# Earlier loads for node and feature tiles, one PSUM bank for keys and values, a fourth for the aggregation

## The chip, the core and the metric

The kernel runs on one core of a Trainium2 chip. The metric is the device time of one execution in microseconds (us); lower is better. The time given for a kernel is the median of its runs, and the profile is that of one execution.

## What is computed

One layer of a graph transformer over 6250 nodes with 256 features and 100000 edges: a graph attention with four heads, a linear attention with eight heads, and a mixture of eight experts. What matters here:

```python
xn = layernorm(x)                                        # node loop
h = xn @ W; h_l, h_r = (a_l * h).sum(-1), (a_r * h).sum(-1)
e = leaky_relu(h_l[row] + h_r[col], 0.2)                 # one score per edge and head
att = exp(e - segment_max(e, row)) / segment_sum(...)
gnn = segment_sum(att * h[col], row)                     # edge loop
k, v = inst_norm(k), inst_norm(v)                        # over the 64 features of a head
dots = einsum('bhnd,bhne->bhde', k, v)                   # edge loop, 50 tiles of 125 nodes
mix = einsum('bhnd,bhde->bhne', q, dots) / n @ Wout.T + bout
x = x + gnn + mix
x = x + moe(layernorm(x))                                # later stages, untouched
```

## The kernel before, in words

The program runs in stages, one after the other: set-up, `node_loop`, `edge_loop`, `token_loop`, `expert_loop`, `combine`. Within a stage each engine has its own list of instructions, in an order written out by hand, and the engines meet through semaphores. SP (SyncE) issues most transfers, strictly in the order of its list: one that waits holds all that stand behind it.

**Node loop (lines 352 to 563).** 50 tiles of 125 nodes. For each tile VectorE takes mean and variance (`moments`, L442, then `aggregate`, `deviation`), normalises (`normalise`, L457), TensorE transposes the tile (`turn`, L492) and multiplies it by the graph weights (`table`, L500), and ScalarE copies the results out (L538, L548 to L551). Beside this, VectorE sorts the edge keys: up to four sort steps per tile (`sort_step`; a pair step is L437 and L438). After some of them the key matrix is transposed by TensorE (L483) and copied back by ScalarE (L522), a "turn"; the next pair step waits for that. There are 175 sort states, 15 of them turns, so tiles 44 to 49 have none. SP's list per tile: load x of tile i (L383, after `xn_ready` of tile i-3), then the stores of tile i-2: features (L387), table row (L389) and left scores (L390), each after the engine that makes it.

**Edge loop (lines 566 to 1101).** The sorted edges form 832 chunks of 128 edges, in 26 batches of 32. GpSimd gathers a table row for each edge, one indirect transfer per chunk (L707), into a ring of 72 chunks; it waits for `agg_done` before it reuses slots. For a chunk, ScalarE (three of four, four instructions L1065) or VectorE (one of four, L799) multiplies the rows by the edge weights into one of four `rhs` buffers; TensorE sums them per node with a one-hot matmul (L1009, two passes) into one of three PSUM banks; VectorE adds the bank to the accumulator (L881), in the order of the chunks, three steps behind.

Step i of batch m also prepares batch m+1. Steps 2 to 16: left scores, by turned one-hots (L775) and matmuls whose operand is picked by a register load (`left`, L972). Step 19: ScalarE copies the right scores out of the gathered rows (L1042), when all gathers of batch m+1 are in. Steps 20 to 31: the twelve pieces of the segment maximum, with scans on VectorE (L813, L827, L831, L845) that alternate with small transposes on TensorE. Step 31: ScalarE's exponential gives the weights of batch m+1 (L1049). The scan of piece 0 (L813) needs the edge borders of batch m+1: `rf`, `rb`, `ra1`, `rb1`, 16 small transfers per batch (L689 to L692).

The linear attention is spread over the same steps, one node tile u per 16 chunks (`attention(u, n)`, n = chunk mod 16). Before the change: TensorE makes keys at n = 1 in bank `KB` (L947) and values at n = 4 in bank `VB` (L954), and at n = 15 adds the products of keys and values to bank `DB` (L959). ScalarE copies and squares the keys at n = 3 and 4 (L1074, L1078) and the values at n = 6 and 7 (L1081, L1083), and takes a root at n = 10 (L1086). VectorE works at n = 9, 11, 12 and 13 (L781 to L792).

SP's list per batch: the feature tiles 2m and 2m+1 (`features_in`, L667), where tile u waits for the value matmul of tile u-2; then `mh_ready` and `do_ready` of batch m-2; then the 16 small transfers of batch m; then the two `lbc` loads of batch m+1 (`locals_in`, L673). The wait in question:

```python
def features_in(u):
    if u >= 2:
        sp.wait_ge(v_ready, u - 1)
    sp.dma_start(xt[:, u % 2, :, :], g.xnt_d[:, u, :, :]).then_inc(xt_in[u % 2], 16)
```

Of the kernel before, what the change touches and what calls it, by code (L numbers as in the profile page):

```python
# [45 lines left out]
LAG = 3  # L46

# [304 lines left out]
def node_loop(nc, g):  # L352

    with ExitStack() as ctx:
        t = Parts(nc, ctx, "node")
        sb, sem, sems = t.sb, t.sem, t.sems
        xin = sb("xin", [TP, 3, D])
# [7 lines left out]
        x_in = sems("x_in", 3)  # L365
# [11 lines left out]
        @block.sync  # L377
        def _(sp):
            for i in range(NT + 2):
                if i < NT:  # L380
                    if i >= 3:
                        sp.wait_ge(xn_ready, i - 2)
                    sp.dma_start(xin[:, i % 3, :], g.x[i * TP:(i + 1) * TP, :]).then_inc(x_in[i % 3], 16)  # L383
                if i >= 2:
                    o, k = i - 2, i % 2
                    sp.wait_ge(xt_copied, o + 1)
                    sp.dma_start(g.xnt_d[:, o, :, :], xt[:, o % 3, :, :]).then_inc(xt_out[o % 3], 16)  # L387
                    sp.wait_ge(tab_ready, o + 1)
                    sp.dma_start(g.table_d[o * TP:(o + 1) * TP, :], tab[:, k, :]).then_inc(tab_out[k], 16)  # L389
                    sp.dma_start(g.hl_d[o * TP:(o + 1) * TP, :], hlt[:, k, :]).then_inc(hl_out[k], 16)  # L390
            for k in range(2):
                sp.wait_ge(tab_out[k], 16 * (NT // 2))
                sp.wait_ge(hl_out[k], 16 * (NT // 2))
            for k in range(3):
                sp.wait_ge(xt_out[k], 16 * len(range(k, NT, 3)))

        @block.vector
        def _(v):
# [41 lines left out]
            def moments(i):  # L440
                v.wait_ge(x_in[i % 3], 16 * (i // 3 + 1))
                v.bn_stats(stats[:, :], xin[:, i % 3, :]).then_inc(stats_ready, 1)  # L442
# [9 lines left out]
            def normalise(i):  # L452
                k = i % 2
                v.wait_ge(rstd_ready, i + 1)
                if i >= 2:
                    v.wait_ge(xt_ready, i - 1)
                v.tensor_scalar(xn[:, k, :], xin[:, i % 3, :], mv[:, k, 0:1], rstd[:, k:k + 1], ALU.subtract, ALU.mult).then_inc(xn_ready, 1)  # L457
# [108 lines left out]
def edge_loop(nc, g):  # L566


    with ExitStack() as ctx:
# [16 lines left out]
        spare = sb("spare", [128, 1024 + 4 * TW + 1024 + 512])  # L586
# [3 lines left out]
        at = 1024 + 4 * TW  # L590
        dif, f1, f2, b1, mh, x, s, mx = (spare[:, at + n * 128:at + (n + 1) * 128] for n in range(8))
        z = x
        oht = spare[:, at + 1024:at + 1024 + 512].bitcast(BF16).rearrange("p (k n) -> p k n", k=2)
# [25 lines left out]
        xt_in = sems("xt_in", 2)  # L619
# [16 lines left out]
        KB, VB, DB, HB, TR, AB = b[0], b[1], b[2], b[3], b[4], b[5:8]  # L636
# [12 lines left out]
        def _(sp):  # L649
# [61 lines left out]
        def _(v):  # L711
# [58 lines left out]
            def turned_onehots(n):  # L770
                m, q = n // 8, n % 8
                v.wait_ge(lbc_in[q // 4], 16 * (m + 1))
                if n >= 2:
                    v.wait_ge(hl_ready, n - 1)
                v.tensor_scalar(oht[:, n % 2, :], (lbc0, lbc1)[q // 4][:, q % 4 * 512:(q % 4 + 1) * 512], g.cst[:, C_PI:C_PI + 1], None,  # L775
                                ALU.is_equal).then_inc(oht_ready, 1)

            def attention(u, n):
                if n == 9:
                    v.wait_ge(sq_ready, 2 * u + 2)  # L780
                    v.tensor_reduce(var[:, :], sq[:, :].rearrange("p (h f) -> p h f", f=MF), axis=AX.X, op=ALU.add).then_inc(var_ready, 1)  # L781
                elif n == 11:
                    v.wait_ge(kstd_ready, u + 1)
                    v.reciprocal(kvr[:, :], kstd[:, :]).then_inc(kvr_ready, 1)
                elif n == 12:
                    v.wait_ge(kvr_ready, u + 1)
                    v.tensor_tensor(scl[:, :], kvr[:, 0:MH], kvr[:, MH:2 * MH], ALU.mult).then_inc(scl_ready, 1)
                elif n == 13:
                    v.wait_ge(scl_ready, u + 1)
                    v.wait_ge(v_copied, u + 1)  # L790
                    vh = vc[:, :].rearrange("p (h f) -> p h f", f=MF)
                    v.tensor_tensor(vh, vh, bc(scl[:, :].unsqueeze(2), [TP, MH, MF]), ALU.mult).then_inc(vs_ready, 1)  # L792

            def weigh(c):
                m, i = c // BL, c % BL
                if c >= 4:
                    v.wait_ge(agg_done, c - 3)
                v.wait_ge(w_ready, m + 1)
                v.tensor_tensor(rhs[:, c % 4, :].rearrange("p (h f) -> p h f", h=GH), gat[:, c % RING, 0:TW].rearrange("p (h f) -> p h f", h=GH),  # L799
                                bc(w[:, m % 2, :].rearrange("p (h c) -> p h c", h=GH)[:, :, i].unsqueeze(2), [128, GH, HW]), ALU.mult).then_inc(wide_ready, 1)  # L800
# [73 lines left out]
            def add(c, at):  # L874
                v.wait_ge(agg_done, c + 1)
                if c % BL == 0:
                    v.wait_ge(scaled, c // BL + 2)
                else:
                    v.wait_ge(acc_done, c)
                a = g.acc[:, ds(at, 1), :].rearrange("p a f -> p (a f)")  # L880
                v.tensor_tensor(a, a, AB[c % 3][:, 0:TW], ALU.add).then_inc(acc_done, 1)  # L881
# [44 lines left out]
            for q in range(2):  # L926
                v.wait_ge(a_done, q + 1)
                v.tensor_copy(mixA[:, 2 * q:2 * q + 2, :], (KB, VB)[q][:, :].rearrange("p (q c) -> p q c", q=2)).then_inc(a_ready, 1)
# [4 lines left out]
        def _(pe):  # L933
# [6 lines left out]
            def attention(u, n):  # L940
                if n == 1:
                    pe.wait_ge(xt_in[u % 2], 16 * (u // 2 + 1))
                    if u >= 1:
                        pe.wait_ge(k_copied, u)
                        pe.wait_ge(sq_ready, 2 * u - 1)
                    for q in range(2):
                        m = pe.matmul(KB[0:TP, :], xt[:, u % 2, q, :], g.wkvT[:, q, 0:INNER], start=(q == 0), stop=(q == 1))  # L947
                    m.then_inc(k_ready, 1)
                elif n == 4:
                    if u >= 1:  # L950
                        pe.wait_ge(v_copied, u)
                        pe.wait_ge(sq_ready, 2 * u)
                    for q in range(2):
                        m = pe.matmul(VB[0:TP, :], xt[:, u % 2, q, :], g.wkvT[:, q, INNER:2 * INNER], start=(q == 0), stop=(q == 1))  # L954
                    m.then_inc(v_ready, 1)
                elif n == 15:
                    pe.wait_ge(vs_ready, u + 1)
                    for p in range(4):
                        m = pe.matmul(DB[:, p * 128:(p + 1) * 128], vc[:, p * 128:(p + 1) * 128], kc[:, p * 128:(p + 1) * 128],  # L959
                                      start=False, stop=True, skip_group_check=True)  # L960
                    m.then_inc(dt_done, 1)

            def left(n):
# [6 lines left out]
                for j in range(4):  # L970
                    o = ((n % 8) * 4 + j) * 3 * GH
                    m = pe.matmul(HB[:, o:o + 3 * GH], oht[:, n % 2, j * 128:(j + 1) * 128],  # L972
                                  hl3[:, ds(at[j], 1), :].rearrange("p a f -> p (a f)"), start=True, stop=True)
# [27 lines left out]
            def gather_rows(c):  # L1001
# [5 lines left out]
                if c >= 3:  # L1007
                    pe.wait_ge(acc_done, c - 2)
                pe.matmul(AB[c % 3][:, 0:TW], oh[:, (c // 4) % 2, c % 4, :], rhs[:, c % 4, :], start=True, stop=True).then_inc(agg_done, 1)  # L1009

            for m in range(-1, NBAT):
                for i in range(BL):
# [8 lines left out]
                    if m >= 0 and c // 16 < NT:  # L1021
                        attention(c // 16, c % 16)
            gather_rows(NCH - 1)
            pe.wait_ge(dt_ready, 2)
            for q in range(4):
                m = pe.matmul((KB, VB)[q // 2][:, (q % 2) * D:(q % 2 + 1) * D], dT[:, q, :], g.woT[:, q, :], start=True, stop=True)
# [10 lines left out]
        def _(act):  # L1037
# [19 lines left out]
            def weigh(c):  # L1057
                m, i = c // BL, c % BL
                if c >= 4:
                    act.wait_ge(agg_done, c - 3)  # L1060
                if i == 0:
                    act.wait_ge(w_ready, m + 1)
                for h in range(GH):
                    j = h * BL + i
                    ins = act.activation(rhs[:, c % 4, h * HW:(h + 1) * HW], gat[:, c % RING, h * HW:(h + 1) * HW], ACT.Copy,  # L1065
# [3 lines left out]
            def attention(u, n):  # L1069
# [9 lines left out]
                elif n == 6:  # L1079
                    act.wait_ge(v_ready, u + 1)  # L1080
                    act.copy(vc[:, :], VB[0:TP, :]).then_inc(v_copied, 1)  # L1081
                elif n == 7:
                    act.activation(sq[:, INNER:2 * INNER], VB[0:TP, :], ACT.Square).then_inc(sq_ready, 1)  # L1083
                elif n == 10:
# [731 lines left out]
```

## Time and profile before

| | us |
|---|---|
| three runs: median (lowest to highest) | 2929.07 (2926.48 to 2929.36) |
| the profiled execution's own time | 2932.48 |
| its span, first to last instruction | 2930.8 |
| TensorE: matmuls busy, share of the span | 1774.7 (61%) |
| VectorE (DVE) busy | 1567.7 (53%) |
| ScalarE (ACT) busy | 1049.4 (36%) |
| GpSimd (POOL) busy | 1132.8 (39%) |
| mean granted TensorE clock, as a share of full speed | 0.723 |

PE is TensorE's matmul side and PEld its weight loads. A line of a timeline has the start in us, the duration in us, the engine, the source line and operation, what it writes and reads, and in brackets how long the engine idled before it and what ended that. A row of grouped instructions has the count and the shortest, median and longest duration in ns, or the busy time and the idle time before them.

### The profile page before, as it was taken

How to read it: one execution, taken by the hardware profiler on the slowest of the kernel's cores; microseconds unless marked ns; L12 is line 12 of the kernel's file. 1: busy time of each engine (PE TensorE's matmuls, PEld its weight loads, DVE VectorE, ACT ScalarE, POOL GpSimd, SP SyncE). 2: the span in 40 equal slices, each digit the busy share in tenths (PEclk: the TensorE clock that was granted, in tenths of full speed). 3: DMA queues.
4: the chain of work that ended last, by engine and by line, in shares of the span. 5: the costliest groups of instructions: out<-in, count | busy, mean ns of one | idle time of the engine just before them, and what ended most of it. 6: DMA issues, size and time to landing. Idle time of an engine off the chain costs nothing. (4 is left out here: it accounts for less than half of the span.)

```text
span 2930.8 us, 39716 instructions
## 1 busy us (share of the span) xinstructions
PE 1774.7 (61%) x7294; PEld 1169.7 (40%) x7295; DVE 1567.7 (53%) x4382; ACT 1049.4 (36%) x3473; POOL 1132.8 (39%) x1169
## 2 busy tenths in 40 slices
PE   4234333167677677677677677574334329999980
PEld 3122222134444344444444344342333316666650
DVE  6655553455565565555555555462556525555543
ACT  0111111056556556556556566461111102222210
POOL 0000000677556556565556566400134343333330
PEclk8555555567777777777778777687665559999995
DMA  2111111544434434433434333606443432222218
GB/s 58 37 42 43 42 38 46 141 126 124 116 96 109 112 98 107 112 103 105 112 100 113 111 104 108 101 9 192 149 124 117 122 106 64 65 61 65 65 51 350
DMA packets 179041, 289.05 MB, mean 99 GB/s; under 512 B 51415, under 2 KB 129108, under 8 KB 178631
## 3 DMA queue, kind: packets, MB, share of 16 engines
q0 software_dynamic: 63040, 147.33, 19.2%
q1 hardware_dynamic: 108007, 125.25, 14.1%
q10 hardware_dynamic: 7840, 14.79, 1.5%
q8 instruction: 51, 0.84, 0.1%
q14 instruction: 103, 0.84, 0.1%
HBM read 225.39 MB, written 61.76 MB: 98 GB/s over the span
## 5 line engine op out<-in xcount | busy, mean ns | idle before, releaser
L707 POOL DMA_INDIRECT all_store<-table_d,mix_colidx x832 | 829.6, 997 | 1082.7 <-DVE mix_colidx L715 527.9
L1065 ACT ACTIVATE edge_spare<-all_store,edge_w 128x65 f32<-128x65 f32 x2496 | 637.3, 338 | 232.6 <-PE bank L1009 230.2
L1009 PE MATMUL bank<-edge_spare 128*128 128x260 f32 x1664 | 635.9, 511 | 33.9 <-DVE acc_acc L881 31.1
L881 DVE TENSOR_TENSOR acc_acc<-acc_acc,bank 128x260 f32 x832 | 346.6, 417 | 318.3 <-PE bank L1009 266.9
L1009 PEld LDWEIGHTS bank<-edge_spare 128*128 128x128 f32 x1664 | 367.6, 246 | 160.4 <-issue 116.5
L1195 POOL DMA_INDIRECT xs_d<-token_xf,token_posi x100 | 126.0, 1260 | 335.7 <-issue 225.1
L1544 POOL DMA_INDIRECT ys_d<-expert_y,expert_goali x106 | 106.0, 1000 | 287.5 <-DVE expert_y L1658 283.0
L1572 PE MATMUL bank<-all_store,expert_xsT 128*128 x424 | 203.8, 603 | 2.4 <-ACT expert_xsT L1611 1.2
L1586 PE MATMUL bank<-all_store,expert_hT 128*128 x848 | 200.7, 380 | 0.7 <-DVE expert_hT L1643 0.7
L492 PE MATMUL bank<-all_cst,node_xn 125*128 125x125 f32 x100 | 33.7, 440 | 259.8 <-DVE node_xn L457 259.8
L972 PE MATMUL bank<-edge_hl,edge_spare 128*128 x832 | 94.3, 178 | 140.7 <-issue 137.3
L1638 DVE TENSOR_TENSOR expert_hb<-bank,expert_b1bc 128x512 f32<-128x512 f32 x106 | 73.3, 692 | 183.3 <-issue 111.4
L972 PEld LDWEIGHTS bank<-edge_hl,edge_spare 128*128 128x128 bf16 x832 | 72.0, 99 | 222.0 <-issue 199.2
L1586 PEld LDWEIGHTS bank<-all_store,expert_hT 128*128 128x128 f32 x848 | 153.1, 191 | 17.2 <-issue 1.1
L813 DVE TENSOR_TENSOR_SCAN edge_spare<-edge_rf,bank 128x128 f32<-128x128 f32 x26 | 10.9, 421 | 249.0 <-DMA edge_rb<-rb_d 247.8
L767 DVE TENSOR_TENSOR edge_spare<-all_cst,edge_local 128x512 f32<-128x512 f32 x208 | 142.5, 686 | 0.0
L1611 ACT COPY expert_xsT<-bank 128x256 f32<-128x256 f32 x106 | 39.4, 372 | 282.7 <-PE bank L1565 282.7
L492 PEld LDWEIGHTS bank<-all_cst,node_xn 125*128 125x128 f32 x100 | 15.4, 207 | 290.5 <-DVE node_xn L457 290.2
L1252 PE MATMUL bank<-all_mixP,token_xTs 128*125 128x256 f32 x100 | 45.0, 544 | 136.9 <-DMA token_xTs<-xnt_d 87.3
L983 PE MATMUL bank<-all_cst,edge_spare 128*1 128x128 f32 x26 | 9.6, 369 | 193.1 <-DVE edge_spare L813 193.1
L442 DVE BATCH_NORM_STATS2 node_stats<-node_xin 125x6 f32<-125x256 f32 x50 | 21.4, 427 | 191.8 <-DMA node_xin<-in_x 191.8
L500 PE MATMUL bank<-node_wa,node_xt 128*125 128x264 f32 x200 | 105.6, 683 | 22.9 <-ACT node_xt L538 22.9
(268 smaller groups left out, 2946.5 us busy)
## 6 DMA issues: line engine op xcount, KB each, us to landing
expert_xs<-xs_d SPq DMA_DIRECT2D x106, 128.0 KB
all_store<-table_d,mix_colidx POOLq DMA_INDIRECT x832
mix_sort<-lrow_d SPq DMA_DIRECT2D x26, 512.0 KB, 4.0
edge_lbc<-lrow_d SPq DMA_DIRECT2D x26, 512.0 KB, 4.9
all_store<-in_L_ffn_W ACTq DMA_DIRECT2D x16, 512.0 KB, 10.5
table_d<-node_tab SPq DMA_DIRECT2D x50, 128.9 KB
sums_d<-acc_acc SPq DMA_DIRECT2D x1, 6370.0 KB, 20.9
token_sums<-sums_d SPq DMA_DIRECT2D x10, 634.8 KB
```

The source lines that it names most:

```text
L500: m = pe.matmul(HB[i % 2][0:TP, 0:D + 2 * GH], xt[:, i % 3, q, :], g.wa[:, q, :], start=(q == 0), stop=(q == 1))
L707: pool.indirect_dma_start(gat[:, c % RING, :], None, g.table_d, bass.IndirectOffsetOnAxis(ap=g.colidx[:, c:c + 1], axis=0)).then_inc(gathe ...
L767: v.tensor_tensor(oh[:, n % 2, :, :], bc(g.iota.unsqueeze(1), [128, 4, 128]), bc(local[:, 4 * n:4 * n + 4].unsqueeze(2), [128, 4, 128]), A ...
L881: v.tensor_tensor(a, a, AB[c % 3][:, 0:TW], ALU.add).then_inc(acc_done, 1)
L972: m = pe.matmul(HB[:, o:o + 3 * GH], oht[:, n % 2, j * 128:(j + 1) * 128], hl3[:, ds(at[j], 1), :].rearrange("p a f -> p (a f)"), start=Tr ...
L1009: pe.matmul(AB[c % 3][:, 0:TW], oh[:, (c // 4) % 2, c % 4, :], rhs[:, c % 4, :], start=True, stop=True).then_inc(agg_done, 1)
L1065: ins = act.activation(rhs[:, c % 4, h * HW:(h + 1) * HW], gat[:, c % RING, h * HW:(h + 1) * HW], ACT.Copy, scale=w[:, m % 2, j:j + 1])
L1195: pool.indirect_dma_start(g.xs_d, bass.IndirectOffsetOnAxis(ap=posi[:, k, s, c:c + 1], axis=0), xf[:, k, c, :], None).then_inc(sent[k], 16)
L1544: pool.indirect_dma_start(g.ys_d, bass.IndirectOffsetOnAxis(ap=goali[:, k, 0:1], axis=0), y[:, k, :], None).then_inc(y_out[k], 16)
L1572: u = pe.matmul(HB[k][:, :], xsT[:, k, q, :], g.w1s[:, ds(e, 1), q, :].rearrange("p a f -> p (a f)"), start=(q == 0), stop=(q == 1))
L1586: u = pe.matmul(YB[k][:, 0:D], hT[:, k, q * 128:(q + 1) * 128], g.w2s[:, ds(e, 1), q, :].rearrange("p a f -> p (a f)"), start=(q == 0), st ...
L1638: v.tensor_tensor(hb[:, k, :], HB[k][:, :], b1bc[:, ds(e, 1), :].rearrange("p a f -> p (a f)"), ALU.add).then_inc(hb_ready, 1)
```

## The change

The node loop holds six x tiles instead of three and loads four tiles ahead. The edge loop holds four feature tiles instead of two, six `rhs` buffers instead of four and three turned one-hots instead of two. Keys and values share bank `KB`; the freed bank makes the aggregation's fourth. Values move from n = 4 to n = 6, behind ScalarE's copy and square of the keys, their copy and square to n = 8 and 9; the product matmuls move from n = 15 to n = 2 of the next tile; ScalarE's root and VectorE's attention steps move one step later. At the end of the stage, bank `TR` takes the place of `VB`.

```diff
+AHEAD = 6
 def node_loop(nc, g):
-        xin = sb("xin", [TP, 3, D])
+        xin = sb("xin", [TP, AHEAD, D])
...
         def _(sp):
+            def tile_in(i):
+                if i >= AHEAD:
+                    sp.wait_ge(xn_ready, i - AHEAD + 1)
+                sp.dma_start(xin[:, i % AHEAD, :], g.x[i * TP:(i + 1) * TP, :]).then_inc(x_in[i % AHEAD], 16)
+            for i in range(AHEAD - 2):
+                tile_in(i)
             for i in range(NT + 2):
-                if i < NT:
-                    if i >= 3:
-                        sp.wait_ge(xn_ready, i - 2)
-                    sp.dma_start(xin[:, i % 3, :], g.x[i * TP:(i + 1) * TP, :]).then_inc(x_in[i % 3], 16)
+                if i + AHEAD - 2 < NT:
+                    tile_in(i + AHEAD - 2)
...
 def edge_loop(nc, g):
-        xt = sb("xt", [128, 2, 2, TP])
+        xt = sb("xt", [128, 4, 2, TP])
-        rhs = spare[:, 1024:1024 + 4 * TW].rearrange("p (k f) -> p k f", k=4)
+        rhs = spare[:, 1024:1024 + 6 * TW].rearrange("p (k f) -> p k f", k=6)
...
-        KB, VB, DB, HB, TR, AB = b[0], b[1], b[2], b[3], b[4], b[5:8]
+        KB, DB, HB, TR, AB = b[0], b[1], b[2], b[3], b[4:8]
...
             def features_in(u):
-                if u >= 2:
-                    sp.wait_ge(v_ready, u - 1)
-                sp.dma_start(xt[:, u % 2, :, :], g.xnt_d[:, u, :, :]).then_inc(xt_in[u % 2], 16)
+                if u >= 4:
+                    sp.wait_ge(v_ready, u - 3)
+                sp.dma_start(xt[:, u % 4, :, :], g.xnt_d[:, u, :, :]).then_inc(xt_in[u % 4], 16)
...
             def turned_onehots(n):
-                if n >= 2:
-                    v.wait_ge(hl_ready, n - 1)
+                if n >= 3:
+                    v.wait_ge(hl_ready, n - 2)
...
             def weigh(c):
-                if c >= 4:
-                    v.wait_ge(agg_done, c - 3)
+                if c >= 6:
+                    v.wait_ge(agg_done, c - 5)
...
         def _(pe):
             def attention(u, n):
                 if n == 1:
-                    pe.wait_ge(xt_in[u % 2], 16 * (u // 2 + 1))
-                    if u >= 1:
-                        pe.wait_ge(k_copied, u)
-                        pe.wait_ge(sq_ready, 2 * u - 1)
+                    pe.wait_ge(xt_in[u % 4], 16 * (u // 4 + 1))
+                    if u >= 1:
+                        pe.wait_ge(v_copied, u)
+                        pe.wait_ge(sq_ready, 2 * u)
...
-                elif n == 4:
-                    if u >= 1:
-                        pe.wait_ge(v_copied, u)
-                        pe.wait_ge(sq_ready, 2 * u)
+                elif n == 6:
+                    pe.wait_ge(k_copied, u + 1)
+                    pe.wait_ge(sq_ready, 2 * u + 1)
...
-                elif n == 15:
-                    pe.wait_ge(vs_ready, u + 1)
+                elif n == 2 and u >= 1:
+                    pe.wait_ge(vs_ready, u)
...
             def gather_rows(c):
-                if c >= 3:
-                    pe.wait_ge(acc_done, c - 2)
-                pe.matmul(AB[c % 3][:, 0:TW], oh[:, (c // 4) % 2, c % 4, :], rhs[:, c % 4, :], start=True, stop=True).then_inc(agg_done, 1)
+                if c >= 4:
+                    pe.wait_ge(acc_done, c - 3)
+                pe.matmul(AB[c % 4][:, 0:TW], oh[:, (c // 4) % 2, c % 4, :], rhs[:, c % 6, :], start=True, stop=True).then_inc(agg_done, 1)
```

## Rows read from the trace of the kernel before

**Rows 1.** Page, part 2: TensorE's busy tenths in 40 slices of the span.

```profile
PE   4234333167677677677677677574334329999980
```

**Rows 2.** Busy us (xcount) of PE, PEld, DVE, ACT, POOL; clock, DMA share, GB/s.

```profile
64.00:474.00 410.00, 143.36 (x370) 86.35 (x370) 234.77 (x496) 61.53 (x241) 0.00 (x0) 0.52 0.15 41
594.00:1999.00 1405.00, 991.11 (x3466) 620.12 (x3466) 797.86 (x2223) 818.42 (x2882) 776.87 (x791) 0.75 0.39 102
```

**Rows 3.** Line L1049, the weights: durations, first and last start.

```profile
L1049 ACT ACTIVATE edge_w<-edge_spare x26: 309/309/311, 594.0 to 1961.8; 128x128 f32<-128x128 f32 x26
```

**Rows 4.** Line L813: what ended its engine's idling, us in all, times.

```profile
  DMA edge_rb<-rb_d: 247.8, 24
```

**Rows 5.** Timeline of batch 10 around step 20.

```profile
1172.94 0.59 ACT L1074 COPY edge_kc<-bank 125x512 f32<-125x512 f32 x1 [3.35 <-PE bank L947]
...
1174.17 1.88 PE L954 MATMUL bank<-mix_wkvT,edge_xt 128*125 128x512 f32 x4
...
1176.08 0.33 SPq L667 DMA_DIRECT2D edge_xt<-xnt_d  x1
...
1183.51 0.42 DVE L813 TENSOR_TENSOR_SCAN edge_spare<-edge_rf,bank 128x128 f32<-128x128 f32 x1 [9.58 <-DMA edge_rb<-rb_d]
```

**Rows 6.** Busy times: hole and rest of batch 10, two parts of batch 24.

```profile
1173.90:1183.50 9.60, 2.59 (x9) 1.14 (x7) 0.03 (x1) 4.91 (x18) 5.62 (x6) 0.85 0.48 133
1183.50:1198.00 14.50, 10.45 (x23) 5.76 (x24) 11.77 (x39) 6.71 (x22) 4.50 (x5) 0.50 0.34 106
1916.60:1945.00 28.40, 23.24 (x105) 15.35 (x104) 18.34 (x49) 19.64 (x70) 0.00 (x0) 0.92 0.00 1
1945.00:1961.80 16.80, 11.59 (x34) 6.64 (x33) 12.60 (x40) 11.88 (x42) 0.00 (x0) 0.71 0.00 0
```

**Rows 7.** Line L707, the gathers: durations; idling until the next is issued.

```profile
L707 POOL DMA_INDIRECT all_store<-table_d,mix_colidx x832: 940/946/13782, 528.9 to 1912.3; - x167
...
  issue: 225.6, 738
```

**Rows 8.** Waits of VectorE, 64 to 474 us: total us, times, longest.

```profile
DVE node_stats L442 <- DMA node_xin<-in_x: 155.8, 42, 6.0
DVE mix_sort L437 <- ACT mix_sort L522: 17.7, 7, 3.1
```

**Rows 9.** Waits of VectorE, 474 to 523 us.

```profile
DVE node_stats L442 <- DMA node_xin<-in_x: 36.0, 6, 7.6
```

**Rows 10.** Timeline of two late tiles of the node loop.

```profile
485.08 0.43 DVE L442 BATCH_NORM_STATS2 node_stats<-node_xin 125x6 f32<-125x256 f32 x1 [7.59 <-DMA node_xin<-in_x]
...
488.47 0.38 SPq L383 DMA_DIRECT2D node_xin<-in_x  x1
...
492.37 0.43 DVE L442 BATCH_NORM_STATS2 node_stats<-node_xin 125x6 f32<-125x256 f32 x1 [6.15 <-DMA node_xin<-in_x]
```

**Rows 11.** Timeline of TensorE at the node loop's end.

```profile
516.58 2.12 PE L500 MATMUL bank<-node_wa,node_xt 128*125 128x264 f32 x4 [0.46 <-ACT node_xt L538]
...
519.58 2.12 PE L500 MATMUL bank<-node_wa,node_xt 128*125 128x264 f32 x4 [0.46 <-ACT node_xt L538]
```

**Rows 12.** Lines L1074 and L1078, copy and square of the keys.

```profile
L1074 ACT COPY edge_kc<-bank x50: 585/585/613, 600.2 to 1944.5; 125x512 f32<-125x512 f32 x50
L1078 ACT ACTIVATE edge_sq<-bank x50: 572/577/580, 601.6 to 1946.0; 125x512 f32<-125x512 f32 x50
```

**Rows 13.** Timeline of batch 24.

```profile
1916.96 1.07 ACT L1065 ACTIVATE edge_spare<-all_store,edge_w 128x65 f32<-128x65 f32 x4
...
1939.67 1.92 PE L959 MATMUL bank<-edge_kc,edge_vc 125*128 125x128 f32 x8
...
1948.22 0.28 DVE L817 COPY edge_row<-bank 1x128 f32<-1x128 f32 x1 [1.48 <-PE bank L983]
```

**Rows 14.** Page, part 5: TensorE's aggregation matmuls.

```profile
L1009 PE MATMUL bank<-edge_spare 128*128 128x260 f32 x1664 | 635.9, 511 | 33.9 <-DVE acc_acc L881 31.1
```

**Rows 15.** Timeline of ScalarE in the first batch.

```profile
624.77 0.41 ACT L1042 COPY edge_hrc<-all_store 128x128 f32<-128x128 f32 x1 [7.58 <-DMA all_store<-table_d,mix_colidx]
```

More of the change, by code:

```diff
@@ L953, in attention @@
                     for q in range(2):
-                        m = pe.matmul(VB[0:TP, :], xt[:, u % 2, q, :], g.wkvT[:, q, INNER:2 * INNER], start=(q == 0), stop=(q == 1))
+                        m = pe.matmul(KB[0:TP, :], xt[:, u % 4, q, :], g.wkvT[:, q, 0:INNER], start=(q == 0), stop=(q == 1))
+                    m.then_inc(k_ready, 1)
+                elif n == 6:
+                    pe.wait_ge(k_copied, u + 1)
+                    pe.wait_ge(sq_ready, 2 * u + 1)
+                    for q in range(2):
+                        m = pe.matmul(KB[0:TP, :], xt[:, u % 4, q, :], g.wkvT[:, q, INNER:2 * INNER], start=(q == 0), stop=(q == 1))
                     m.then_inc(v_ready, 1)
-                elif n == 15:
-                    pe.wait_ge(vs_ready, u + 1)
+                elif n == 2 and u >= 1:
+                    pe.wait_ge(vs_ready, u)
                     for p in range(4):
@@ L971, in left @@
                     o = ((n % 8) * 4 + j) * 3 * GH
-                    m = pe.matmul(HB[:, o:o + 3 * GH], oht[:, n % 2, j * 128:(j + 1) * 128],
+                    m = pe.matmul(HB[:, o:o + 3 * GH], oht[:, n % 3, j * 128:(j + 1) * 128],
                                   hl3[:, ds(at[j], 1), :].rearrange("p a f -> p (a f)"), start=True, stop=True)
@@ L1020, in _ @@
                             piece(m + 1, i - 20)
-                    if m >= 0 and c // 16 < NT:
+                    if m >= 0 and (c // 16 < NT or c == 16 * NT + 2):
                         attention(c // 16, c % 16)
@@ L1025, in _ @@
             for q in range(4):
-                m = pe.matmul((KB, VB)[q // 2][:, (q % 2) * D:(q % 2 + 1) * D], dT[:, q, :], g.woT[:, q, :], start=True, stop=True)
+                m = pe.matmul((KB, TR)[q // 2][:, (q % 2) * D:(q % 2 + 1) * D], dT[:, q, :], g.woT[:, q, :], start=True, stop=True)
                 if q % 2:
@@ L1078, in attention @@
                     act.activation(sq[:, 0:INNER], KB[0:TP, :], ACT.Square).then_inc(sq_ready, 1)
-                elif n == 6:
+                elif n == 8:
                     act.wait_ge(v_ready, u + 1)
[L1081 to L1084, printed above, removed]
+                    act.copy(vc[:, :], KB[0:TP, :]).then_inc(v_copied, 1)
+                elif n == 9:
+                    act.activation(sq[:, INNER:2 * INNER], KB[0:TP, :], ACT.Square).then_inc(sq_ready, 1)
+                elif n == 11:
                     act.wait_ge(var_ready, u + 1)
```

41 lines of the change are left out of this document (19 added, 22 removed).

## The prediction, written before the changed kernel was timed

> **What bounds the kernel now.** I began with TensorE's busy tenths over the span [rows 1]: it is full only in the last stage, so the two stages that the change touches may be bound by waits. The sums by stretch [rows 2] give their size: the sort and node tiles run from 64 us on, the edge batches from 594 to 1999 us; what follows until 2931 us is not touched. The rest is read stage by stage.
>
> *Edge batches.* The weights of a batch (L1049) come 26 times, first at 594.0 and last at 1961.8 us [rows 3]: 25 periods of 1367.8 / 25 = 54.7 us. VectorE's scan L813 waits for a small DMA, 247.8 us in 24 batches [rows 4]. The timeline of one batch shows why [rows 5]: the value matmul of step 20 (L954) begins at 1174.17 us, and only when it is done does SP get past `features_in` (L667 issued at 1176.08). Behind that on SP stand the 16 loads of `rf`, `rb`, `ra1` and `rb1`, and the scan starts at 1183.51, after 9.58 us of idling. These loads are small; they are late because SP, in order, first waits for a feature buffer. In the hole TensorE does 2.59 us of work in 9.6, and behind it the granted clock is 0.50, the 1.2 GHz level [rows 6].
>
> What would bind without the hole is seen in two places. Of a mean period with batch 10's hole, 54.7 - 9.6 = 45.1 us are left. In batch 24, whose next scan waits for nothing, the period is 1961.8 - 1916.6 = 45.2 us: 28.4 us in which TensorE is 23.2 us busy at clock 0.92, then 16.8 us in which VectorE is 12.6 us busy [rows 6]. A floor under both is GpSimd: 0.946 us a gather and 225.6 / 738 = 0.31 us to issue it [rows 7], 32 x 1.25 = 40.2 us a batch.
>
> *Node loop.* VectorE waits for x tiles 155.8 us up to 474 us [rows 8] and 36.0 us after it [rows 9]. One tile shows the cycle [rows 10]: L442 of a tile at 485.08, the next load issued at 488.47, when the stores of an older tile are out, and its L442 at 492.37.
>
> **The change part by part.**
>
> *Node loads.* A load goes out four tiles ahead instead of one. SP makes the same four issues per tile, and the new wait (`xn_ready` of tile i-2) stands before waits on later steps of that same tile, so nothing is queued longer. Both sums of x waits go, but something else is late next. The 410 us up to 474 hold 234.8 of VectorE's work [rows 2], 155.8 for x, 17.7 for turns of the sort [rows 8] and 1.7 unexplained. Of 15 sort turns only seven show a wait, 2.5 us each; the others lie under an x wait. With that cover gone each shows its own, and in some slots the table matmuls of a tile (2.12 us [rows 11]) or its transposes stand ahead of the turn on TensorE. I take 2.9 us for 14 turns, 41 us in place of 17.7. New: 234.8 + 1.7 + 41 = 277.5, a gain of 132. Tiles 44 to 49 have no sort step and take 7.3 us each now [rows 10]; then table matmuls, transposes and copies alternate, as the last tiles do 3.0 us apart (516.58 to 519.58 [rows 11]): 5 x 4.3 = 22 less. The first load has nothing to hide under and still costs 3 us. **Node loop: 132 + 22 - 3 = 151 us.** Bounds: 192 if the turns stay covered, 125 if each costs 4.8 us.
>
> *Feature tiles four deep.* `features_in(u)` now waits for the value matmul of tile u-4, so a batch's small loads go out after step 22 of the loop pass before the one that needs them: 30 steps of 45.2 / 32 = 1.4 us ahead, where they needed 7.4 us (1176.08 to 1183.51). Before them on SP stand only `mh_ready` and `lbc` loads of older batches. The 247.8 us go.
>
> *Keys and values in one bank.* The value matmul moves from step 4 to 6 and must wait for ScalarE's copy (0.585 us) and square (0.577 us) of the keys [rows 12]. No row shows that wait. Its lower end is nothing: five steps of 1.4 us lie between the two matmuls, and ScalarE needs copy, one weighted chunk (1.07 us [rows 13]) and square, 2.2 us. Its upper end is these 2.2 us for each of 50 tiles. I take nothing, which the five steps are nearest to. The Trainium skill, PSUM — Partial Sum Buffer, section Summary: rules for kernel authors, says to let a running matmul write another bank than the one being read, which speaks against this edit; with the full 2.2 us the sum would be 50 x 2.2 = 111 us later, and no run here shows it yet. The move has a gain too: at step 20 the value matmul stands ahead of a transposition for which VectorE idles 1.48 us (L817 [rows 13]); at step 22 VectorE has two scans to do before TensorE is next needed. It can hardly lose, since step 23 asks TensorE for no piece.
>
> *Products at step 2.* The eight passes of L959 leave step 15 for step 2 of the next tile, and ScalarE's key copy stands behind them. TensorE's work per batch is the same. ScalarE, being ahead, already idles 3.35 us at that copy [rows 5]; now it idles longer and is then at most a step ahead. The price lies between 0 and 1.92 us (the slower of the two sets in batch 24 [rows 13]) per tile; I take 0.3, nearer to 0, since that idling is spare time.
>
> *More buffers.* Six weighted buffers let ScalarE run further ahead, which it already is. A fourth bank takes away L1009's waits on L881, 31.1 us in all [rows 14], or 1.2 a batch; a third turned one-hot is of that kind. VectorE still adds in chunk order, so I count 0 and keep the 1.2 for the range.
>
> Sum per batch: 45.2 - 1.4 (the value matmul's place) + 0.6 (two tiles) = **44.4 us**. The first batch is longer: its right scores wait for gathers until 624.77 us [rows 15], and from there one step and the 16.8 us of batch 24's second part follow: 624.8 + 0.4 + 16.8 - 594.0 = 48 us. The stretch becomes 48 + 24 x 44.4 = 1114 us against 1367.8: **254 us less.** The last batch (37 us) and all later stages stay.
>
> Total 151 + 254 = 405 us. The profiled execution took 2932.48 us, its span 2930.8; 2932.5 - 405 = 2527.5. The median of the runs is 3.4 us below that execution: **2524 us.** A difference of 0.2%, 5.9 us, is about what a measurement of this kernel can tell from none.
>
> **The rivals.**
>
> *Gathers bind.* If the wider buffers close TensorE's and VectorE's gaps, the batch falls to GpSimd's 40.2 us: 24 x 4.2 = 101 us less, 2423 us. For it: TensorE and VectorE are each idle for some 10 us of batch 24. Against: batch 24 ran with nearly every gather done and still needed 45.2 us. Chance 0.07.
>
> *The shared bank is not hidden.* ScalarE, held at the key copy until the products are done, has no lead, and the value matmul waits for its square: 111 us more, 2635 us. The rule of the Trainium skill named above is this case. For it: between steps 19 and 27 ScalarE has 2.3 us of copies and squares and six chunks, 6.4 us, to do in some 11 us, besides a root. Against: the five steps between the matmuls. Chance 0.13.
>
> *The small loads stay late.* If `lbc` or `mh_ready` on SP held them as long as the feature buffer did, the edge change would not do what it says and only the node loop would gain: 2524 + 248 = 2772 us. Against: both come from the loop pass before. Chance 0.05.
>
> *Slower.* Keys, products and values block one another in the one bank, so that TensorE stops in every tile for whole rounds of ScalarE. It decides from 405 / 50 = 8.1 us per tile. Two rounds of copy, square and one chunk are 4.5 us, and with two more chunks 6.6; at 10 us, it would be 2524 + 500 = 3024 us. Chance 0.02.
>
> **How the numbers follow.** My forecast has 0.73; its own range is 2450 to 2610 us, from periods of 43 to 47 us (34 less, 62 more) and the node loop's bounds. Taking in the shared-bank case, and leaving out the gathers, the late loads and the slower case (0.14 together) with thin tails of my own, the range is 2450 to 2640 us. Faster 0.97, the same 0.01, slower 0.02.
>
> **What would show it.** Right: L813 and L442 without DMA waits; x loads issued several tiles early; `rf` loads issued half a pass before their scan; periods of L1049 of 44 to 45 us; a granted clock above 0.8 in the batches; sort waits on L522 of some 40 us. Wrong: periods over 47 us with L954 or L1009 waiting for ScalarE (shared bank), or near 40 with GpSimd never held by L1009 (gathers); a scan that still waits for a DMA; or sort turns of 5 us and more in the place of the x waits.

## The result and the profile after

The changed kernel takes **2615.0 us** (median of four runs, 2609.3 to 2616.5) against 2929.2 us for the kernel before, timed beside it: a ratio of 0.8925, interval 0.891 to 0.894. The forecast was 2524 us with a range of 2450 to 2640. The direction was right and the range holds, but 91 us of the gain did not come. The profiled span fell from 2930.8 to 2612.5 us, 318.3 us less where 405 were forecast.

First the sizes of the stages. These are four lines of the kernel after: the weights (now L1053) with their first and last start, what the scan (now L818) idled for, and the first step of a node tile (now L447) with what it idled for.

```profile
L1053 ACT ACTIVATE edge_w<-edge_spare x26: 309/309/310, 437.1 to 1648.2; 128x128 f32<-128x128 f32 x26
...
  PE bank L984: 38.9, 26
...
L447 DVE BATCH_NORM_STATS2 node_stats<-node_xin x50: 418/420/428, 64.8 to 351.4; 125x6 f32<-125x256 f32 x50
...
  DMA node_xin<-in_x: 3.3, 1
```

The first weights start at 437.1 us where they started at 594.0 [rows 3]: 156.9 us less ahead of the batches. The 25 periods take 1211.1 us where they took 1367.8: 156.7 less. Behind the last weights 964.3 us are left of the span where 969.0 were: 4.7 less. The three make up the 318.3. Both kinds of DMA wait are gone: the scan waits only for its transposition, 1.5 us a time, in place of 247.8 us for small loads [rows 4], and the x tiles cost one wait of 3.3 us in place of 155.8 and 36.0 [rows 8, 9]. A part of the x waits came back as turns of the sort, as VectorE's waits from 60 to 365 us show (total us, times, longest):

```profile
DVE mix_sort L442 <- ACT mix_sort L527: 40.8, 14, 4.7
```

So what is missing is in the batches: **48.44 us a period** (1211.1 / 25) in place of the forecast's 44.4. Page, part 2, TensorE's tenths and its granted clock, and the busy times of the whole stretch of batches:

```profile
PE   4455543777777777777777778624334299999970
...
PEclk9556556788888788888888888866666599999985
```

```profile
437.10:1648.20 1211.10, 933.58 (x3390) 561.48 (x3390) 789.35 (x2170) 783.59 (x2784) 798.58 (x791) 0.84 0.45 118
```

The holes are gone from the tenths and the mean clock rose from 0.75 [rows 2] to 0.84, and TensorE's work takes 933.6 us where the same 25 periods of the kernel before had 967.8; 277.5 us of idling are left. The groups of lines in this stretch (busy us, mean ns of one, idle before) say which work is slow, and TensorE's waits say what it stands behind:

```profile
L1013 PE MATMUL bank<-edge_spare 128*128 128x260 f32 x1598 | 545.1, 462 | 72.6 <-ACT edge_spare L1069 57.7 <-DVE acc_acc L886 13.3
...
L958 PE MATMUL bank<-mix_wkvT,edge_xt 128*125 128x512 f32 x200 | 145.0, 865 | 0.0
...
L952 PE MATMUL bank<-mix_wkvT,edge_xt 128*125 128x512 f32 x200 | 132.1, 797 | 0.0
...
L1078 ACT COPY edge_kc<-bank 125x512 f32<-125x512 f32 x50 | 29.3, 586 | 227.5 <-PE bank L963 225.1 <-PE bank L952 2.3
```

```profile
PE bank L1013 <- ACT edge_spare L1069: 57.7, 91, 1.1
```

The value matmuls (L958) take 145.0 us, the key matmuls (L952) 132.1; the same work took 99.6 and 99.0 us in the kernel before. The aggregation went the other way, from 614.3 us (L1009) to 545.1. These are the groups of the batches before:

```profile
L1009 PE MATMUL bank<-edge_spare 128*128 128x260 f32 x1596 | 614.3, 515 | 21.7 <-DVE acc_acc L881 19.0 <-ACT edge_spare L1065 0.5
...
L954 PE MATMUL bank<-mix_wkvT,edge_xt 128*125 128x512 f32 x200 | 99.6, 622 | 0.0
...
L947 PE MATMUL bank<-mix_wkvT,edge_xt 128*125 128x512 f32 x200 | 99.0, 618 | 0.0
```

The aggregation (L1013) waits 57.7 us for ScalarE's weighted chunks. ScalarE's key copy (L1078) idles 225.1 us behind the products (L963), 4.7 us a time. And the value matmul itself has no idle time before it. One tile of batch 14 in the timeline (start, us, line, operation, idle before and what ended it):

```profile
1120.20 2.50 PE L952 MATMUL bank<-mix_wkvT,edge_xt 128*125 128x512 f32 x4
...
1123.08 1.14 PE L963 MATMUL bank<-edge_kc,edge_vc 125*128 125x128 f32 x8
...
1124.05 1.04 PE L1013 MATMUL bank<-edge_spare 128*128 128x260 f32 x4
1124.31 0.58 ACT L1078 COPY edge_kc<-bank 125x512 f32<-125x512 f32 x1 [3.81 <-PE bank L963]
...
1124.79 1.07 ACT L1069 ACTIVATE edge_spare<-all_store,edge_w 128x65 f32<-128x65 f32 x4
...
1125.91 0.30 PEld L1013 LDWEIGHTS bank<-edge_spare 128*128 128x128 f32 x2 [0.82 <-ACT edge_spare L1069]
...
1127.35 0.70 PE L1013 MATMUL bank<-edge_spare 128*128 128x260 f32 x2 [0.73 <-ACT edge_spare L1069]
...
1129.50 3.75 PE L958 MATMUL bank<-mix_wkvT,edge_xt 128*125 128x512 f32 x4
```

ScalarE stands idle 3.81 us until the products are done, then copies, weighs chunk 4, squares and weighs chunk 5. TensorE, with nothing long to do meanwhile, waits for chunk 4 and again for chunk 5, and the value matmul behind them takes 3.75 us where one took 1.88 [rows 5]. The busy times of these three pieces show the granted clock (the third figure from the end):

```profile
1123.00:1125.90 2.90, 2.18 (x21) 1.87 (x19) 1.78 (x6) 1.59 (x6) 1.90 (x3) 1.00 0.36 96
1125.90:1129.50 3.60, 1.93 (x8) 1.04 (x9) 2.19 (x6) 3.31 (x13) 2.94 (x3) 0.83 0.76 236
1129.50:1133.25 3.75, 3.75 (x6) 1.66 (x6) 0.00 (x0) 0.00 (x0) 0.94 (x1) 0.50 0.34 94
```

It is 1.00 in the first piece, 0.83 in the second, which holds the waits for the chunks, and 0.50, the 1.2 GHz level, for the whole value matmul. This is not so in every tile: 28 of the 50 value matmuls take 3.4 to 3.75 us, the other 22 take 1.95 to 1.98. The next tile of the same batch waits for both chunks too, and its value matmul runs at full clock:

```profile
1151.98 0.71 PE L1013 MATMUL bank<-edge_spare 128*128 128x260 f32 x2 [0.70 <-ACT edge_spare L1069]
...
1153.42 0.71 PE L1013 MATMUL bank<-edge_spare 128*128 128x260 f32 x2 [0.62 <-ACT edge_spare L1069]
...
1154.40 1.98 PE L958 MATMUL bank<-mix_wkvT,edge_xt 128*125 128x512 f32 x4
```

```profile
1151.00:1154.40 3.40, 1.95 (x8) 0.81 (x7) 2.31 (x9) 3.40 (x14) 1.89 (x2) 1.00 0.30 84
1154.40:1156.38 1.98, 1.98 (x6) 1.02 (x6) 0.75 (x3) 0.88 (x4) 1.62 (x2) 1.00 0.43 100
```

So a wait ahead of it does not by itself make a value matmul slow. What decides it from tile to tile is not shown.

### The profile page after: what moved, and what is told of

Same layout as the page of the kernel before. It is cut to its first block and busy times, and to the rows that moved or that the text cites. A ratio compares the mean times of both kernels' runs of the same rounds, so it can differ in the third digit from the quotient of the medians.

```text
span 2612.5 us, 39716 instructions
## 1 busy us (share of the span) xinstructions
PE 1734.4 (66%) x7294; PEld 1123.0 (43%) x7295; DVE 1579.1 (60%) x4382; ACT 1037.7 (40%) x3473; POOL 1154.3 (44%) x1169
## 5 line engine op out<-in xcount | busy, mean ns | idle before, releaser
L712 POOL DMA_INDIRECT all_store<-table_d,mix_colidx x832 | 852.2, 1024 | 746.2 <-DVE mix_colidx L720 370.0
L1069 ACT ACTIVATE edge_spare<-all_store,edge_w 128x65 f32<-128x65 f32 x2496 | 629.1, 338 | 6.4 <-PE bank L1013 4.0
L1013 PE MATMUL bank<-edge_spare 128*128 128x260 f32 x1664 | 567.9, 463 | 80.5 <-ACT edge_spare L1069 59.1
L1013 PEld LDWEIGHTS bank<-edge_spare 128*128 128x128 f32 x1664 | 333.1, 223 | 234.3 <-ACT edge_spare L1069 123.6
L958 PE MATMUL bank<-mix_wkvT,edge_xt 128*125 128x512 f32 x200 | 145.0, 865 | 0.0
L952 PE MATMUL bank<-mix_wkvT,edge_xt 128*125 128x512 f32 x200 | 132.1, 797 | 0.0
L442 DVE TENSOR_TENSOR mix_sort<-mix_sort 128x512 f32<-128x512 f32 x153 | 104.5, 683 | 42.3 <-ACT mix_sort L527 40.8
L1078 ACT COPY edge_kc<-bank 125x512 f32<-125x512 f32 x50 | 29.3, 586 | 227.5 <-PE bank L963 225.1
```

The lines of the kernel that those rows point to most:

```text
L712: pool.indirect_dma_start(gat[:, c % RING, :], None, g.table_d, bass.IndirectOffsetOnAxis(ap=g.colidx[:, c:c + 1], axis=0)).then_inc(gathe ...
L952: m = pe.matmul(KB[0:TP, :], xt[:, u % 4, q, :], g.wkvT[:, q, 0:INNER], start=(q == 0), stop=(q == 1))
L958: m = pe.matmul(KB[0:TP, :], xt[:, u % 4, q, :], g.wkvT[:, q, INNER:2 * INNER], start=(q == 0), stop=(q == 1))
L1013: pe.matmul(AB[c % 4][:, 0:TW], oh[:, (c // 4) % 2, c % 4, :], rhs[:, c % 6, :], start=True, stop=True).then_inc(agg_done, 1)
L1069: ins = act.activation(rhs[:, c % 6, h * HW:(h + 1) * HW], gat[:, c % RING, h * HW:(h + 1) * HW], ACT.Copy, scale=w[:, m % 2, j:j + 1])
```

## The experiments

Three readings stood against each other at first. **P**: the products in front of the key copy take ScalarE's lead, and TensorE pays. **B**: the shared bank makes keys, products and values wait on one another. **L**: batch 24, from which the forecast took its period, flattered it, and the loads alone would give no more. Each ratio is to the kernel before, timed beside it, with its interval in brackets; a period is 1/25 of the time from the first to the last weights in one profiled execution. Executions of one kernel lie some 10 us apart here (18 in one case, named below), so periods that differ by less than 0.4 us are not told apart.

**The loads alone** (the kernel before, six x tiles, four feature tiles), and each kind by itself.

```diff
-        xin = sb("xin", [TP, 3, D])
+        xin = sb("xin", [TP, AHEAD, D])
...
-        xt = sb("xt", [128, 2, 2, TP])
+        xt = sb("xt", [128, 4, 2, TP])
...
-                if u >= 2:
-                    sp.wait_ge(v_ready, u - 1)
+                if u >= 4:
+                    sp.wait_ge(v_ready, u - 3)
```

> The kernel before with the two earlier loads alone (x tiles four ahead, four feature tiles); keys and values keep their own banks, products stay at step 15, three aggregation banks. Theory P (the products at step 2 take ScalarE's lead) and theory B (the shared bank makes the value matmul wait): neither is in this kernel, so the period of the weights comes to about 45 us, as in the last full batch of the kernel before, and the time to about 2615 - 25 x 3.4 = 2530 us. Theory L (batch 24 of the kernel before flattered the period because no gathers ran in it): 48 us and about 2605 us.

> The kernel before with the x tiles four ahead alone. By the sum of the prediction 151 us less than before, 2778 us; if the sort turns are covered, up to 192 less, 2737 us; the sort waits on ScalarE's copy grow from 17.7 to about 41 us.

> The kernel before with four feature tiles alone. The scan's waits for the small loads, 247.8 us, go; the period falls from 54.7 to about 45.7 us as with both loads, so 225 us less than before, 2700 us. If the two loads help each other (the gathers start later against the batches), the period is 47 us or more, 2735 us.

Both loads: 2550.2 us, 0.8723 [0.8681, 0.8765], period 45.74. The x tiles alone: 2771.9 us, 0.9481 [0.9444, 0.9518], 151.1 us less. The feature tiles alone: 2700.5 us, 0.9237 [0.921, 0.9264], 222.5 us less, period 45.46. The two add up (373.5 against 372.9), and the periods stand 0.3 to 0.5 above the 45.2 of batch 24. L falls. And the kernel after, which has more edits, is *slower* than the loads alone, by 59 us if the two ratios are compared (0.8925 and 0.8723): the other edits cost that much.

**A second buffer for the key copies**, added to the kernel after, so that the copy needn't wait for the products of the tile before.

```diff
-        kc, vc, sq = sb("kc", [TP, INNER]), sb("vc", [TP, INNER]), sb("sq", [TP, 2 * INNER])
+        kc, vc, sq = sb("kc", [TP, 2, INNER]), sb("vc", [TP, INNER]), sb("sq", [TP, 2 * INNER])
...
-                    if u >= 1:
-                        act.wait_ge(dt_done, u)
-                    act.copy(kc[:, :], KB[0:TP, :]).then_inc(k_copied, 1)
+                    if u >= 2:
+                        act.wait_ge(dt_done, u - 1)
+                    act.copy(kc[:, u % 2, :], KB[0:TP, :]).then_inc(k_copied, 1)
```

> The changed kernel with two buffers for the copied keys, so that ScalarE's key copy no longer waits for the product matmuls of the tile before. Theory P: the idling of ScalarE at the key copy falls from 4.7 to under 3 us a tile, TensorE's waits for weighted chunks go, the period falls from 48.4 to about 45 us, the time to about 2530 us. Theory B: key copy earlier, but the value matmul still waits in the one bank: 48 us, 2605 to 2615 us.

> The changed kernel with two key buffers once more, timed for an interval: 2515 us, 0.860 of the kernel before, against 0.8925 of the changed kernel.

2515.2 us, 0.8604 [0.8558, 0.8649], period 44.43; timed a second time, 2513.5 us, 0.8602 [0.8584, 0.8619], period 44.38. That is the forecast's period and, within 11 us, its time. Timeline of the same place, then TensorE's waits and the busy times over the batches:

```profile
1061.51 0.58 ACT L1078 COPY edge_kc<-bank 125x512 f32<-125x512 f32 x1 [2.40 <-PE bank L952]
...
1061.85 1.14 PE L963 MATMUL bank<-edge_kc,edge_vc 125*128 125x128 f32 x8
...
1066.69 1.95 PE L958 MATMUL bank<-mix_wkvT,edge_xt 128*125 128x512 f32 x4
```

```profile
PE bank L1013 <- ACT edge_spare L1069: 3.3, 5, 1.1
```

```profile
431.70:1542.60 1110.90, 882.96 (x3390) 546.24 (x3390) 790.97 (x2171) 783.99 (x2785) 796.00 (x791) 0.85 0.48 128
```

The copy starts as soon as the keys are there and runs beside the products. TensorE's wait for chunks falls from 57.7 to 3.3 us. Of the 100.2 us between the two stretches of batches, 50.6 are TensorE's busy time (933.58 - 882.96) and the other 49.6 its idling.

**Banks of their own** for keys and values, with three aggregation banks, in the kernel after and in the one with two key buffers.

```diff
-        KB, DB, HB, TR, AB = b[0], b[1], b[2], b[3], b[4:8]
+        KB, VB, DB, HB, TR, AB = b[0], b[1], b[2], b[3], b[4], b[5:8]
```

> The changed kernel with a bank each for keys and values again, and three aggregation banks; products stay at step 2. Theory B: the period falls to about 45 us, the time to about 2530 us. Theory P: the key copy still idles 4.7 us a tile, period 48 to 49 us, time 2610 to 2630 us.

> Two key buffers and own banks for keys and values, so three aggregation banks: against the kernel with two key buffers this prices the shared bank against the fourth aggregation bank. Theory P (all that was lost lay in the key copy's wait): period 44.4 us as there, give or take 1, time 2515 us, give or take 25. Theory B (the shared bank costs something once the key copy is free): 1 to 2 us a period less, 2465 to 2490 us.

2607.6 us, 0.892 [0.8877, 0.8962], period 48.28 beside 48.44; and 2518.2 us, 0.8613 [0.8581, 0.8646], period 44.72 beside 44.43. Neither time can be told from its partner's. The key copy still idles behind the products (223.4 us, L964 in this kernel). B falls, and the fourth aggregation bank shows no gain either.

```profile
  PE bank L964: 223.4, 48
```

**The wider buffers**: six weighted buffers and three turned one-hots added to the loads alone, and taken from the kernel with two key buffers.

```diff
-                if c >= 4:
-                    act.wait_ge(agg_done, c - 3)
+                if c >= 6:
+                    act.wait_ge(agg_done, c - 5)
```

> The kernel before with the earlier loads, six weighted buffers and three turned one-hots, the attention as before. If the wider buffers are worth nothing, as I counted them: the same as with the loads alone, within 10 us. If they let ScalarE cover the key copy: 1 us a period, 25 us less.

> Two key buffers, but four weighted buffers and two turned one-hots as before the change. If the wider buffers are worth nothing: 44.4 us a period, 2515 us. If ScalarE needs them to get over the key copy and the value copy: 45 to 46 us, 2530 to 2555 us.

2542.5 us, 0.8697 [0.8647, 0.8747], period 45.48 in place of 45.74; and 2515.0 us, 0.8602 [0.8577, 0.8627], period 44.53 in place of 44.43. Neither difference can be told from none: the buffers show no worth.

**The products back at step 15**, in the kernel after, with its one key buffer.

```diff
-                elif n == 2 and u >= 1:
-                    pe.wait_ge(vs_ready, u)
+                elif n == 15:
+                    pe.wait_ge(vs_ready, u + 1)
```

> The changed kernel, one key buffer, with the products back at step 15 of their own tile; values stay at step 6, so VectorE scales them at step 14 and TensorE meets it one step later. Theory P: ScalarE's key copy waits only for the key matmul again, under 3.5 us a tile; the loss there goes, but TensorE now waits for VectorE's scaling, which no run has shown (0 to 1.5 us a tile): period 44.5 to 47.5 us, 2515 to 2590 us. If the place of the products is not what costs: 48.4 us, 2610 us.

2592.3 us, 0.8866 [0.8825, 0.8908], period 47.18. The two runs took 2583.4 and 2601.2 us, and the period is that of the faster. Nothing holds the key copy now but the keys, the products (L963) never wait for VectorE's scaling, and still at most 1.3 of the 4 us a batch come back. TensorE goes on waiting for chunks, and the value matmuls stay slow (137.3 us):

```profile
PE bank L1013 <- ACT edge_spare L1069: 38.4, 74, 1.1
```

So P, as it stood, was not the whole of it: something else that the change had moved was in play. The value matmul had left step 4, which is the step ahead of chunks 4 and 5.

**The products alone at step 2**: both loads, the wider buffers, own banks, values at step 4 as in the kernel before; with one key buffer and with two.

```diff
-                elif n == 15:
-                    pe.wait_ge(vs_ready, u + 1)
+                elif n == 2 and u >= 1:
+                    pe.wait_ge(vs_ready, u)
```

> The kernel before with both kinds of loads ahead, six weighted buffers and three turned one-hots (2542.47 us, period 45.48), and of the other edits the products' move to step 2 alone: values stay at step 4, keys and values keep their own banks, one key buffer. Read as the place of the products alone (they stand ahead of the key copy, whatever comes behind): the loss of some 4 us a batch is here too, period 48 to 49.5, 2605 to 2645 us. Read as each edit's own price, added up (from products at step 15 to step 2 the period went from 47.18 to 48.44 with the values at step 6): period 46.7, about 2573 us. Read as TensorE having nothing long between the key matmul and the weighted chunks 4 and 5 while ScalarE copies and squares the keys: with the values at step 4 it has the value matmul there, so little is lost: period 45 to 46, 2530 to 2557 us, and TensorE waits under 10 us in all for ScalarE's chunks.

> The same with a second buffer for the key copies, so that the copy does not wait for the products: values at step 4, products at step 2. Set against the kernel after with the second key buffer (values at step 6, 2513.5 us, period 44.38) it gives the worth of the values' place. If the values' move is worth the forecast's 1.4 us a batch on its own: period 45.8, about 2549 us. If the products beside the key copy bring the gain and the values' place brings nothing: period 44.4, about 2514 us.

One buffer: 2555.2 us, 0.8732 [0.8718, 0.8747], period 45.93. Two: 2533.0 us, 0.8645 [0.8629, 0.8661], period 45.36. With one buffer, ScalarE's wait at the key copy is nearly as long as in the kernel after (209.7 against 225.1 us), and the trace gives 0.45 us a batch as its cost (the times of the two kernels, 0.8732 and 0.8697, have intervals that overlap). What ScalarE waited for over the batches, then one tile in the timeline:

```profile
ACT edge_kc L1079 <- PE bank L964: 209.7, 48, 7.5
```

```profile
1015.54 1.06 PE L964 MATMUL bank<-edge_kc,edge_vc 125*128 125x128 f32 x8
...
1016.43 1.04 PE L1014 MATMUL bank<-edge_spare 128*128 128x260 f32 x4
1016.68 0.59 ACT L1079 COPY edge_kc<-bank 125x512 f32<-125x512 f32 x1 [6.90 <-PE bank L964]
1017.17 1.07 ACT L1070 ACTIVATE edge_spare<-all_store,edge_w 128x65 f32<-128x65 f32 x4
1017.42 1.88 PE L959 MATMUL bank<-mix_wkvT,edge_xt 128*125 128x512 f32 x4
...
1019.13 0.60 PE L1014 MATMUL bank<-edge_spare 128*128 128x260 f32 x2
...
1019.72 0.71 PE L1014 MATMUL bank<-edge_spare 128*128 128x260 f32 x2
```

The order up to the copy is that of batch 14 above, but the value matmul now fills the time in which ScalarE copies, weighs and squares. It takes 1.88 us, and the chunks are there when it ends. The aggregation's group on the page has 0.8 us of waiting for ScalarE in all:

```profile
L1014 PE MATMUL bank<-edge_spare 128*128 128x260 f32 x1664 | 604.5, 488 | 42.7 <-DVE acc_acc L886 40.6 <-issue 1.2 <-ACT edge_spare L1070 0.8
```

The closest pair for the values' place is the kernel just shown (values at step 4) and the kernel after with own banks (values at step 6). The busy times over the batches are, first with the values at step 6 and then at step 4:

```profile
431.90:1638.90 1207.00, 945.85 (x3390) 564.21 (x3390) 788.09 (x2169) 783.95 (x2784) 802.51 (x791) 0.83 0.44 118
```

```profile
435.00:1583.20 1148.20, 917.78 (x3388) 569.82 (x3389) 781.88 (x2169) 778.43 (x2785) 774.53 (x791) 0.81 0.47 124
```

TensorE's wait for chunks, with the values at step 6:

```profile
PE bank L1014 <- ACT edge_spare L1070: 57.8, 89, 1.1
```

Of the 58.8 us between them, 28.1 are TensorE's busy time and 30.7 its idling. Its waits for chunks differ by more, 57.0 us, so some of its other waits are shorter with the values at step 6. The two kernels differ in more than the value matmul: ScalarE's copy and square of the values, its root and VectorE's attention steps stand one or two steps later too. No run moved these apart.

All periods together (us a batch; values at step 4 were run with own banks only):

| | values at step 4 | values at step 6, own banks | values at step 6, one bank |
|---|---|---|---|
| products at step 15 | 45.48 | not run | 47.18 |
| products at step 2, one key buffer | 45.93 | 48.28 | **48.44** (the change) |
| products at step 2, two key buffers | 45.36 | 44.72 | 44.43, 44.38 |

## Why the prediction was right, and where it was wrong

**The range: it holds by luck.** The forecast's own range ended at 2610 us. The measured 2615.0 lies inside 2450 to 2640 only because the shared-bank case was taken in, and the cause of that case did not act.

**Node loads: right.** 151 us were forecast; the x tiles alone gave 151.1, closer than could be expected with an interval of 11 us to either side. The sort turns, 41 us in 14, came as 40.8 in 14.

**Small loads: right.** All DMA waits of the scan went. The period without them, 45.2 from batch 24 alone, measured 45.74, 0.5 more.

**The value matmul's place: the step that failed.** It was to gain 1.4 us a batch, since it leaves the place ahead of a transposition at step 20, and "it can hardly lose, since step 23 asks TensorE for no piece". That looked at the place it goes to. With the products as they are in the change it *costs* 2.35 us a batch (48.28 - 45.93), and with the products at step 15 it still costs 1.7 (47.18 - 45.48, with the one bank). The gain that was counted on is in the traces: VectorE's wait at that transposition (now L822) is 37.0 us in 25 times with the values at step 4 and 18.7 with them at step 6, own banks and one key buffer in both; with two key buffers and one bank it is 1.1. The cost comes from the place that the value matmul leaves: at step 4 it was the work that TensorE had while ScalarE copied and squared the keys. The forecast had even listed those 2.2 us (copy, chunk, square), but only as something that the value matmul might wait for. It never waits; the aggregation does, 57.7 us in all, some 52 of them between a tile's keys and its values, where chunks 4 and 5 stand, and in 28 of 50 tiles the value matmul behind it is slow. Only with the key copy beside the products does the move not lose: by the periods it gains 0.6 us with own banks (45.36 to 44.72) and 1.0 with the shared one (44.38). Of the ratios, 0.8645 against 0.8613 and 0.8602, only the second is told from no gain.

**Products at step 2: right by itself.** 0.6 us a batch was taken; 0.45 was measured with the values at step 4, which the times do not tell from none, and 1.3 with them at step 6 (48.44 - 47.18). The reason given, that ScalarE's idling is spare time, holds where TensorE has the value matmul meanwhile. How much the two edits lean on each other, the second key buffer shows: with the products at step 2 it is worth 0.6 us a batch with the values at step 4 (45.93 to 45.36) and 4.0 with them at step 6 (48.44 to 44.43).

**The shared bank and the buffers: right at nothing.** The Trainium skill, PSUM — Partial Sum Buffer, section Summary: rules for kernel authors, says that where PSUM is read while a matmul runs, the target should be a different bank, or at least a different quadrant. With one bank for keys and values, the matmul of the one has to wait until the other has been read. The runs show no price for that here: with banks of their own the periods are 48.28 and 44.72 against 48.44 and 44.43.

The terms as measured: 45.74 (loads) - 0.26 (buffers) + 0.45 (products) + 2.35 (values' place) + 0.16 (the banks) = 48.44. As forecast: 45.2 + 0 + 0.6 - 1.4 + 0 = 44.4. Of the 4.0 us between them, 3.75 are the values' place (3.1, if it is priced with the products at step 15: 47.18 - 45.48 + 1.4). These terms are differences of single profiled executions; behind the loads, the values' place is the only one that is clear of their spread. Over 24 or 25 periods that is the missing 97 us of the edge stretch (156.7 against 254); the node part and the end gave 5.9 and 4.7 more than forecast, and 87 of span are left.

**The rivals.** The shared-bank case named 2635 us, 20 from the result, and its picture of ScalarE without a lead is what the trace shows; its cause, the value matmul waiting for the square in a shared bank, is not. The sign that the prediction named for this case, periods over 47 us with L1009 waiting for ScalarE, did come (48.44 us; 57.7 us of waits), but it does not single the case out: with own banks it is there as well (48.28; 57.8). Gathers did not bind: 44.4 us is the shortest period seen, above their 40.2. The loads were not late, and nothing went slower.

The mechanism rests on the timelines and waits of these arrangements: TensorE's wait for chunks is 0.5 to 0.8 us with the values at step 4, 3.3 with the products beside the copy, 38.4 with neither there and 57.7 with the products in front of it. Slow value matmuls (2.8 us or more) go along with it: none and one of 50 with the products at step 2 and the values at step 4, 2 beside the copy, 24 and 28 in the last two. Why the last two differ by only 1.3 us a batch, when the products also delay the copy by several us, was not followed further.

The best kernel here is the change with the second key buffer: 2513.5 us, 0.8602 [0.8584, 0.8619], some 95 us faster than the change by the ratios. With narrower buffers or own banks added (0.8602, 0.8613) it can't be told from this.

## What to carry to other kernels

When an instruction is moved, price the place it leaves as well as the place it goes to: ask which other engine was working under its cover, and who waits for that engine next. Edits that lean on the same cover can't be priced one by one: the second key buffer was worth 0.6 us a batch in one place of the values and 4.0 in the other. Put them into one timeline together. And when work moves ahead of a copy into a single buffer, look for the wait that keeps the old contents alive: a second buffer here turned a loss of some 60 us against the loads alone into a gain of about 35.

## What was not expected of the hardware

A higher mean clock did not make every group of matmuls faster. Over the batches the kernel after was granted 0.84, and the kernel with the values at step 4 and the products at step 2 (one key buffer) only 0.81. The aggregation matmuls go with the mean, 545.1 us in the first and 582.1 in the second; yet the value matmuls took 145.0 us in the first and 95.8 in the second, as its group shows:

```profile
L959 PE MATMUL bank<-mix_wkvT,edge_xt 128*125 128x512 f32 x200 | 95.8, 601 | 0.0
```

In batch 14 of the kernel after, the value matmul of the first tile, right behind the waits for the chunks, ran at 0.50, and that of the next tile, behind waits of the same kind, at 1.00. So the mean says little about one group, and a wait ahead of a matmul does not settle it either: the clock has to be read for the matmul in question.

The key matmuls took 130.6 us even in the kernel with the second key buffer. The runs show with what this goes: with the products at step 15 the keys took 97.0 to 102.4 us and the products 73.8 to 92.6; with the products at step 2, 114.5 to 132.1 and 53.7 to 54.8. What the products gained there, the keys lost in part or in full. No run tried to change that.
